# Layer one of a four-layer graph kernel: adjacency tiles loaded in pairs with 4 KB runs, and three tail steps one unit later

### Which function is being tuned?

```python
def _L0_gnn_ref(states, adj, W_msg, b_msg, W_ih, W_hh, b_ih, b_hh):
    agg = adj @ states
    msg = jax.nn.relu(agg @ W_msg.T + b_msg)
    return _gru_cell(msg, states, W_ih, W_hh, b_ih, b_hh)   # r, z, n gates

h = jnp.maximum(_layernorm(x, axis=-1), 0.0)
x = x + _L0_gnn_ref(h, adj, ...)
h = jnp.maximum(_layernorm(x, axis=-1), 0.0)   # source of the next layer
x = x + _L1_gnn_ref(h, adj, ...)               # uses adj.T
x = x + _L2_gnn_ref(..., adj, ...)             # uses adj, layers 3 and 4 as well
x = x + _L3_gnn_ref(..., adj, ...)
```

### Which lines change?

In layer one a load now brings 512 rows by 1024 columns, so each row is a run of 4 KB where it was 2 KB. The same 4 MB are used as two slots of 2 MB (`pairs` lies over `ring`). A pair is loaded in two halves of 1 MB, the first two blocks of 128 rows and then the other two, after the pair two before it has been copied out; only the very first pair comes in two column halves of 2 KB runs. TensorE waits for both halves at the start of each pair. The stores of a pair are issued between and ahead of its loads. At the start the other blocks of x come after the whole first pair. In the table, the transpose back to nodes moves from unit 19 to 20, the residual from 20 to 21, the copy of x and the statistics from 21 to 22, the normalisation from 24 to 25, and its transpose from 27 to 28. The first loads of layer two wait for whole pairs.

```diff
+        with nc.sbuf_tensor("pairs", [P, SLOTS // 2, B, 2 * C], F32) as pairs:
+            pass
         ring = sb("ring", [P, SLOTS, B, C])
...
-            "npre": (12, 13), "n": (14, 14), "mix": (15, 15), "mixed": (16, 16), "to_nodes": (19, 13), "x_new": (20, 19),
-            "keep_x": (21, 20), "stats": (21, 19), "norm": (24, 21), "hT": (27, 18), "h_t": (28, 24), "proj": (30, 21),
+            "npre": (12, 13), "n": (14, 14), "mix": (15, 15), "mixed": (16, 16), "to_nodes": (20, 13), "x_new": (21, 19),
+            "keep_x": (22, 20), "stats": (22, 19), "norm": (25, 21), "hT": (28, 18), "h_t": (28, 24), "proj": (30, 21),
...
+            def first_body(g, first):
+
+                for m in range(TILES // 2):
+                    slot, wrap = m % 2, m < 2
+                    rows = adj[bass.ds(g * C, C), bass.ds(2 * m * C, 2 * C)].rearrange("(b p) c -> p b c", p=P)
+                    if first and m == 0:
+                        for c in range(2):
+                            sp.dma_start(pairs[:, 0, :, c * C:(c + 1) * C], rows[:, :, c * C:(c + 1) * C]).then_inc(adj_in[c], 16)
+                    elif first and wrap:
+                        for c in range(2):
+                            sp.dma_start(pairs[:, slot, 2 * c:2 * c + 2, :], rows[:, 2 * c:2 * c + 2, :]).then_inc(adj_in[2 * slot + c], 16)
+                    else:
+                        at = (g - 1, 2 * m + TILES - SLOTS) if wrap else (g, 2 * m - SLOTS)
+                        store(*at, 0)
+                        store(*at, 1)
+                        at = (at[0], at[1] + 1)
+                        store(*at, 0)
+                        sp.wait_ge(hi_ready, g * BLOCKS + (2 * m - 2) * B)
+                        sp.dma_start(pairs[:, slot, 0:2, :], rows[:, 0:2, :]).then_inc(adj_in[2 * slot], 16)
+                        store(*at, 1)
+                        sp.dma_start(pairs[:, slot, 2:4, :], rows[:, 2:4, :]).then_inc(adj_in[2 * slot + 1], 16)
+                    if first and wrap:
+                        for b in range(3 if m else 1, GROUPS if m else 3):
+                            load_x(b)
...
                     if q == L0:
-                        sp.wait_ge(hi_ready, done * B)
+                        sp.wait_ge(hi_ready, GROUPS * BLOCKS - (2 - k // 2 * 2) * B)
...
+        def pair_arrived(engine, g, first, k):
+
+            if first and k < 2:
+                engine.wait_ge(adj_in[k], 16)
+                return
+            for half in range(2):
+                engine.wait_ge(adj_in[2 * (k // 2 % 2) + half], 16 * (g * (TILES // SLOTS) + k // SLOTS + 1))
...
-                    if jb % B == 0:
-                        tile_arrived(pe, p, g, jb // B)
+                    if jb % (2 * B) == 0 or first and jb == B:
+                        pair_arrived(pe, g, first, jb // B)
                     for b in range(B):
-                        last = nc.tensor.transpose(t_ps[jb % LAG][:, b * P:(b + 1) * P],
-                                                   ring[:, (jb // B) % SLOTS, b, (jb % B) * P:(jb % B + 1) * P], ident[:, :])
+                        c = jb % (2 * B) * P
+                        last = nc.tensor.transpose(t_ps[jb % LAG][:, b * P:(b + 1) * P], pairs[:, jb // (2 * B) % 2, b, c:c + P], ident[:, :])
```

More of the change, by code:

```diff
@@ L239, in store @@
                              t_out[:, k % 2, 2 * half:2 * half + 2, :]).then_inc(kept_out[2 * (k % 2) + half], 16)
+            def first_body(g, first):
[21 more added lines that the diff above has]
+                            load_x(b)
             def body(p, g, first):
+                if p == L0:
+                    first_body(g, first)
+                    return
                 for k in range(TILES):
                     s, wrap = k % SLOTS, k < SLOTS
-                    storing = p == L0 and not (first and wrap) or p == L1 and first and wrap
-                    at = (g, k - SLOTS) if k >= SLOTS else ((GROUPS if p == L1 else g) - 1, k + SLOTS)
+                    storing = p == L1 and first and wrap
                     if storing:
-                        store(*at, 0)
+                        store(GROUPS - 1, k + SLOTS, 0)
                     q = p - 1 if first and wrap else p
@@ L265, in body @@
                     else:
-                        row, col = (k, g) if p == L1 else (g, k)
-                        tile = adj[bass.ds(row * C, C), bass.ds(col * C, C)]
+                        tile = adj[bass.ds(k * C, C), bass.ds(g * C, C)]
                         sp.dma_start(ring[:, s, :, :], tile.rearrange("(b p) c -> p b c", p=P)).then_inc(adj_in[s], 16)
                     if storing:
[L270 to L274, removed]
+                        store(GROUPS - 1, k + SLOTS, 1)
             sp.sem_inc(out_stored, 16)
@@ L726, in body @@
                         if jb % B == 0:
-                            tile_arrived(act, p, g, TILES - 1)
+                            pair_arrived(act, g, first, TILES - 1)
                         if not (first and jb % B < 2):
                             act.wait_ge(last_summed, g * B + jb % B - 1)
-                        nc.scalar.activation(junk[:, jb % 2, :], ring[:, (TILES - 1) % SLOTS, jb % B, :], ACT.Copy,
+                        nc.scalar.activation(junk[:, jb % 2, :], pairs[:, 1, jb % B, C:2 * C], ACT.Copy,
                                              accum_out=deg_part[:, bass.ds(g * B + jb % B, 1), TILES - 1]).then_inc(last_summed, 1)
```

### What does the profiler show before the change?

One profiled execution on the slowest core, in us unless ns is written; L12 is line 12 of the kernel. 1 busy time (PEld: TensorE's weight loads), 2 busy tenths in 40 slices (PEclk: granted clock), 3 DMA queues, 4 the chain that ended last, 5 costly groups with the idle time before them and its releaser, 6 DMA issues. The chain is left out here.

```text
span 1263.5 us, 19659 instructions
## 1 busy us (share of the span) xinstructions
PE 1179.1 (93%) x5452; PEld 710.3 (56%) x5452; DVE 919.2 (73%) x1702; ACT 763.5 (60%) x1645; POOL 383.9 (30%) x333
## 2 busy tenths in 40 slices
PE   5999999999998999999999999999999899999995
PEld 4777777777776333333333345666665556555663
DVE  5665665655656989998999965666666777777775
ACT  5866666666676556564556335555556566666663
POOL 4644444444434232332233532111112410000000
PEclk9999999999999999999999999999999999999998
DMA  9999999999999557665766657788888567777771
GB/s 324 320 371 349 342 343 350 344 332 351 349 339 352 175 170 235 205 195 192 233 199 201 198 200 278 289 292 293 292 292 295 188 239 255 272 267 270 273 264 61
DMA packets 115532, 340.74 MB, mean 270 GB/s; under 512 B 7728, under 2 KB 17200, under 8 KB 99120
## 3 DMA queue, kind: packets, MB, share of 16 engines
q1 hardware_dynamic: 108672, 337.67, 77.7%
q10 hardware_dynamic: 6832, 2.76, 0.8%
HBM read 271.19 MB, written 69.21 MB: 269 GB/s over the span
## 5 line engine op out<-in xcount | busy, mean ns | idle before, releaser
L1015 DVE TENSOR_TENSOR split_lo_t<-ring,split_hi_t 128x1024 fp32r<-128x1024 f32 (+1 forms) x128 | 231.1, 1807 | 74.0 <-ACT split_hi_t L679 54.8
L1067 DVE TENSOR_TENSOR t_lo<-t_ps,t_hi 128x512 fp32r<-128x512 f32 x256 | 171.8, 687 | 142.3 <-ACT t_hi L746 142.0
L457 PE MATMUL acc_ps<-att_p,nat_a 128*128 128x512 f32 x512 | 244.2, 614 | 21.0 <-POOL att_p L1217 11.5
L679 ACT ACTIVATE split_hi_t<-ring 128x1024 fp32r<-128x1024 f32 (+1 forms) x128 | 189.9, 1484 | 88.8 <-DMA ring<-kept 88.5
L1187 POOL TENSOR_TENSOR t_out<-t_hi,t_lo 128x512 f32<-128x512 f32 x128 | 166.9, 1307 | 195.1 <-DVE t_lo L1067 183.7
L457 PEld LDWEIGHTS acc_ps<-att_p,nat_a 128*128 128x128 f32 x512 | 91.8, 192 | 166.9 <-issue 132.7
L437 PE MATMUL t_ps<-split_hi_t,src_hi 128*128 128x512 f32 x384 | 175.5, 457 | 2.8 <-DVE split_lo_t L1015 1.8
L746 ACT ACTIVATE t_hi<-t_ps 128x512 fp32r<-128x512 f32 x256 | 148.8, 601 | 33.4 <-PE t_ps L494 30.7
L494 PE MATMUL t_ps<-ident,ring 128*128 128x128 f32 x1024 | 155.9, 276 | 8.9 <-DMA ring<-in_adj_dram 8.9
L494 PEld LDWEIGHTS t_ps<-ident,ring 128*128 128x128 f32 x1024 | 130.1, 143 | 44.5 <-issue 9.5
L1058 DVE SCALAR_TENSOR_TENSOR att_w<-t_ps,exp_ms,ring 128x512 f32<-128x512 f32 x224 | 153.2, 740 | 0.0
(11 more groups left out here) (166 smaller groups left out, 1489.7 us busy)
## 6 DMA issues: line engine op xcount, KB each, us to landing
ring<-in_adj_dram SPq DMA_DIRECT2D x128, 1024.0 KB, 7.5
ring<-kept SPq DMA_DIRECT2D x128, 1024.0 KB, 4.8
kept<-t_out SPq DMA_DIRECT2D x128, 512.0 KB, 8.2
x_all<-in_x_dram SPq DMA_DIRECT2D x8, 256.0 KB, 8.6
out_dram<-x_new ACTq DMA_DIRECT2D x8, 256.0 KB, 4.3
w_nat<-in_L_gnn_W_ih_dram ACTq DMA_DIRECT2D x1, 192.0 KB, 4.6
w_nat<-in_L_gnn_W_hh_dram ACTq DMA_DIRECT2D x1, 192.0 KB, 6.4
w_nat<-in_L_gnn_W_msg_dram ACTq DMA_DIRECT2D x1, 64.0 KB, 2.7
```

What stands on the lines that cost most here:

```text
L457: nc.tensor.matmul(acc_ps[:, :], nat_a[:, jb, :], att_p[:, jb % PBUFS, :], start=jb == 0, stop=jb == BLOCKS - 1).then_inc(att_mm, 1)
L679: nc.scalar.activation(split_hi_t[:, k % 4, 0:SPLIT[p], :], ring[:, k % SLOTS, B - SPLIT[p]:B, :], ACT.Copy).then_inc(split_hi, 1)
L1015: nc.vector.tensor_tensor(split_lo_slot(p, k), ring[:, k % SLOTS, B - SPLIT[p]:B, :], split_hi_t[:, k % 4, 0:SPLIT[p], :].bitcast(F32), AL ...
L1067: nc.vector.tensor_tensor(t_lo[:, jb % LAG, :], t_ps[jb % LAG][:, :], t_hi[:, jb % LAG, :].bitcast(F32), ALU.subtract).then_inc(lo_ready, 1)
```

### What were the times without the change?

| | before |
|---|---|
| time, median of 3 | 1268.63 us |
| the profiled execution: time | 1265.28 us |
| the profiled execution: span | 1263.5 us |
| busy TensorE | 1179.1 us (93%) |
| busy VectorE | 919.2 us (73%) |
| busy ScalarE | 763.5 us (60%) |
| busy GpSimd | 383.9 us (30%) |
| moved by DMA | 340.74 MB, 270 GB/s mean |
| adjacency loads (layers one and two) | 128 of 1024 KB, 7.5 us median to landing |
| loads of the kept tiles (layers three and four) | 128 of 1024 KB, 4.8 us |
| stores of the kept tiles | 128 of 512 KB, 8.2 us |

### Faster or slower?

New time over old: 1.0137, so slower.

The changed kernel takes 1287.18 us (median of 4, 1281.17 to 1288.73) against 1268.58 us of the kernel before: ratio 1.0137, 95% interval 1.0099 to 1.0175. It is 18.6 us slower by the medians, whose ratio is 1.0147. The two profiled spans differ by 22.1 us, 1285.6 against 1263.5 us.

What follows compares the result with a forecast made beforehand. It took TensorE and the DMA engines both to be full from 60 to 390 us. Terms of -9 (table), +5 (pair waits), +2 (start) and 2 us back from stores took 1268.6 to 1264.5 us, range 1252 to 1279.

Steps and rivals of the forecast that it cites:

- 2 us back from the stores: Layer one: fewer waits of the stores give 2 us back in the forecast's sum.
- TensorE waits about 1 us once in each group: +5 us: Thinnest pair: units last 9.8 us, less about 2 until slot release; loads take 7 plus about 2 us; +5 over layer one.
- the thin third pair: Each group's thinnest pair, where TensorE has least other work; the forecast gave its eight units 9.8 us.
- The start: Start of layer one: second and third x blocks come behind one more megabyte, +3 us, of which 2 should stay.
- The table, put at -9 us: Layer one's seven tails: later transposes save 0.76 us plus half the second wait, 0.5 us: 1.3 us x 7 = 9.
- 4 KB runs: Layer one's loads: 4 KB reads estimated at 360 GB/s for the mix, just sufficing against the 354 needed.
- the forecast's own scaling: DMA rate priced at full share: layer two 192 GB/s at 0.60 gives 320, layer three 292 at 0.80 gives 365.
- the 320 that the forecast took from layer two: Price of 2 KB runs: layer two's 192 GB/s at share 0.60, so 320 GB/s when full.
- The opposite case in the forecast: Layer one: every pair about 1 us late, 31 times, about 1285 us; 1276 if half; slower overall had 0.28.

### Why was the prediction wrong?

The forecast was 1264.5 us (1252 to 1279), faster with 0.47; the kernel took 1287.18 us, 18.6 us more than before. It expected 9 us from the later table entries against 5 us of waiting for pairs and 2 us at the start, with 2 us back from the stores.

- **The main cause of the slowdown** is that pairs of 2 MB, in two slots and in row halves, reach TensorE late. A pair can be asked for only when the pair two before it is released, and TensorE needs all of it at once. In the six middle groups (9.8 us longer) TensorE waited 14.2 us for pairs, up to 3.1 us at a time, and the clock granted behind four of these waits was halved, about 6.8 us more. The rest comes from the queue's order at the two edges of layer one: 6.7 us at the start and 4.2 us in the last group. With a slot released as soon as TensorE had read it, and the store put behind both halves, no such wait was left between 60 and 390 us, and the kernel was 7.7 us above the kernel before, not 18.6. With x loaded in its old order at the start and two stores issued ahead of the wait at the end of the layer, it was 9.1 us above. These two were not run together.
- **The shape of the halves is a part of it.** With the same two slots and waits, but with each pair loaded as two column halves of 2 KB runs, the kernel was 8.0 us above the kernel before. TensorE still waited for pairs in the middle groups, but 7.3 us, and with other waits gone these groups took 291.93 us (291.53 before). Why pairs in row halves come later stays open.
- **The step that failed, in its size:** "TensorE waits about 1 us once in each group: +5 us". The place was right, behind the thin third pair. But the mean wait there was 2.2 us and all pair waits of the middle groups were 14.2 us. The forecast had TensorE ready for the pair 7.8 us after the issue and the pair landed after 9. In the case looked at closely TensorE was ready after 9.4 us, and the pair landed 12.4 us after the issue of its first half. The forecast counted the pair and one store, 2.6 MB; 4.37 MB went through the DMA engines in that time. (About 1 us in each of seven groups would also have been 7 us, not 5.)
- **Not in the sum at all:** the clock behind a wait. It was granted in full all through 60 to 390 us before, and I priced each wait at its own length. Four dips of 1.7 us are more than the net growth of the waits (3.8 us).
- **The start**, put at 3 us with 2 to stay, cost 6.7. I counted the second and third blocks of x; the traces point to the fourth and fifth, which VectorE needs at its first unit and which came behind 4 MB in place of 2 (it waited 3.12 us for them, and not at all before). With only the second and third moved back the first copy stayed at 73.25 us; with all moved back it came to 69.28, against 66.39 before the change. A pair wait of 1.39 us is part of the loss too.
- **The seam to layer two** was missed: a wait widened from one tile to a pair stood ahead of a store in the same queue. The last group took 4.2 us more, partly for a late pair. With an earlier release, and so without late pairs, it took 5.4 us more, and with the stores first the group was back at 47.69 us.
- **The table, put at -9 us**, did not pay by itself. With the old loads and only the table moved, the kernel took 5.5 us more than before (1272.98 against 1267.49 us), and TensorE's waits from 60 to 390 us were 13.3 us, as before (13.1): those on the mixed state were gone, those on the normalised nodes had grown from 7.4 to 10.1 us. In the changed kernel the latter were 1.1 us, but with the pairs released earlier and none late they were back at 8.5 us. So it was the late pairs, more than the table, that gave VectorE the time. Why the table alone costs 5.5 us isn't shown.
- **4 KB runs**, put at 360 GB/s for the mix: 335 GB/s at share 0.92, about 364 at full share by the forecast's own scaling. But by the same scaling 2 KB runs in pairs reach 360, not the 320 that the forecast took from layer two; the price from another layer did not carry over.
- The opposite case in the forecast, pairs about 1 us late at many places (1276 to 1285 us), was the nearer one. Its sum was low: 31 us less the 9 us saved is 22 us more, about 1291 us. As it came, pairs were late at seven places in the middle groups, and the slow clock, the start and the seam made up the rest.

### What carries over to other kernels?

Doubling a transfer in the same memory shortens how far ahead it can be issued and doubles what must land before work goes on: compare the span from the release of the slot to TensorE's need of it with the landing under load, counting the stores already in the queue, at the stretch with the least other work. A wait widened to a larger unit also delays whatever stands behind it in the same queue, stores and small early inputs alike, so the order has to be reread at both ends of the loop. And a wait of 2 to 3 us on TensorE may bring a slow clock behind it: here that cost about 1.7 us on top, in some cases and not in others.

### What was not expected of the hardware?

- Four pair waits of 2.18 to 3.05 us in the middle groups were followed by a granted clock of 0.50 for a while, about 1.7 us of lost time each. But with two x blocks loaded earlier at the start and nothing else changed, waits of 2.73 and 2.96 us there had no slow clock behind them; with x in its old order and the end of the layer reordered, a wait of 1.89 us had one and a wait of 2.40 us had none. So the length of the wait alone doesn't decide it. The middle groups, whose code is the same in these three kernels, took 301.37, 295.09 and 299.42 us with four, no and three such dips. This is a likely part of the spread of 1281 to 1289 us between executions of the changed kernel; the others left no trace to show it.
- At a DMA share of 1.00 and 347 GB/s the engines still had some room: with the same 2 KB runs, loaded in pairs, they gave 346 GB/s at 0.96, and with 4 KB runs 348 GB/s at 0.94.
- Loading the same 2 MB as two row halves of 4 KB runs made the kernel slower than as two column halves of 2 KB runs (1287.18 against 1275.49 us), although the rate scaled to full share is no lower (364 against 360 GB/s). TensorE waited 14.2 us for pairs in the middle groups with the first and 7.3 us with the second; the cause isn't shown.
